# The pointwise convolutions of layer 0 turned by 64x64 tiles: both partition halves of a pair map written in PSUM

## The chip, the cores and the metric

One Trainium2 chip, all 8 cores. Each core computes one half (28 of 56 rows, with the halo it needs) of one of the four images; the cores exchange nothing. The metric is the device time of one launch in microseconds, taken on the slowest core. In the text PE is TensorE, DVE is VectorE, ACT is ScalarE; the last two move the results of PE out of PSUM.

## The reference

Four layers run one after the other on maps of 32 channels and 56x56 pixels. The change touches the end of layer 0 and the first step of layer 1:

```python
# layer 0, after window attention and a gated residual
for dw, ga, ba, pw, gb, bb in ((dw1, g1, b1, pw1, g2, b2), (dw2, g3, b3, pw2, g4, b4)):
    x = silu(bn(conv(x, dw, pad=1, groups=CH), ga, ba, 1e-05))   # depthwise 3x3
    x = silu(bn(conv(x, pw), gb, bb, 1e-05))                     # pointwise 1x1
# layer 1
for _ in range(3):
    t = relu(conv(x, w1) + b1)
    x = x + (conv(t, w2) + b2) / 3
x = relu(x)
```

Layer 2 is a 3x3 convolution with a norm and a local attention, layer 3 a feed-forward block with a piecewise activation. All of it is float32 on PE except the tables of layer 3.

## The kernel before

The program is one hand-ordered instruction list for each engine, tied together by counting semaphores (`S[...]`); no scheduler changes the order, so an engine does exactly what its block says, in that order.

From the end of layer 0 to the end of layer 1 a core holds its image as **pair maps**. Its rows are cut into an upper and a lower half, `h` = 0 and 1. A map `X[h]` or `HID[h]` has 64 partitions (two rows of 32 channels: a pair of rows) called `MAIN[h]`, and on the other 64 partitions (`NEXT[h]`) the same data moved by one pair. A 3x3 convolution then needs three column shifts with all 128 partitions as contraction: `conv_pairs` (L698) issues six matmuls of 128 rows by 64 columns of the array for one chunk, three for each half `h`, and the two halves use the two column halves of the array. Each map is worked in two chunks of pairs (`two_chunks`): 9 and 6 of 15, or 8 and 6 of 14. A chunk of 8 pairs is 8 x 56 = 448 columns, of 9 pairs 504, of 7 pairs 392, of 6 pairs 336.

The pointwise products (`conv1`, L522) take a flat map (`dw_map`, or `UB`, printed as plain_b), 128x128 weights that keep each half on its own 64 partitions, and leave one bank. From there the data has to reach `MAIN` and `NEXT` of two maps:

- After `pw1`, ScalarE makes one SiLU of 128 partitions into the flat `pw_map` (printed, like `dw_map`, as near_products), then ScalarE and DVE copy the pieces of it into `HID[0]` and `HID[1]` (`hidden`, L1413 and L1121: for DVE, three of 64 partitions and one of 32).
- After `pw2`, ScalarE writes `MAIN` of each half by a SiLU of 64 partitions (L1421) and DVE copies it to `NEXT` (L1128); `share_edges` (L1082) copies one pair over the seam between the halves.

All pair maps have one printed name, keys_and_wv_then_pairs. The order on PE around this is: `dw1` in two chunks, `pw1` in two, `dw2` in two, four matmuls of zeros that write banks 2 and 3 (L732, signal `x_banks`), `pw2` in two, then for each step of layer 1 `w1` in two chunks and `w2` in two. `w2` adds onto a seed (3x + b2) that ScalarE and DVE write into banks 2 and 3 (`seeded`, L1441 and L1146); before the change each of them writes both seeds right behind the hidden values of the first `w1` chunk (L1431 and L1136).

Of the kernel before, what the change touches and what calls it, by code (L numbers as in the profile page):

```python
# [52 lines left out]
STEPS = 3  # L53
# [134 lines left out]
def program(nc, d):  # L188
    ctx = ExitStack()
    with ctx:  # L190
# [183 lines left out]
        def copies_needed(t):  # L374
# [11 lines left out]
            prep_mm zero_qk2 prep_sb prep_done d23_w identb  # L386
            dw1_mm dw1_act pw1_mm x3_flat dw2_mm dw2_act pw2_mm
            x_main x_next0 x_next1 x_edge x_banks seed_act seed_dve l1_c1 hid_act hid_dve l1_c2 x_act x_dve xr_copy
# [119 lines left out]
        def _(pe):  # L508
# [12 lines left out]
            def conv1(src, pack, bk):  # L521
                return nc.tensor.matmul(psum[:, bk, 0:src.shape[-1]], pack, src, start=True, stop=True)  # L522
# [171 lines left out]
            def conv_pairs(maps, entries, pack, first, n, bk, onto_seed=False):  # L694
# [6 lines left out]
                return mm  # L701

            def x_wait(chunk):

                if chunk < L1_CHUNK + 2:
                    pe.wait_ge(S["x_main"], 2 * (chunk + 1))
                    pe.wait_ge(S["x_next0"], chunk + 1)
                    pe.wait_ge(S["x_next1"], chunk + 1)
                    if chunk % 2:
                        pe.wait_ge(S["x_edge"], (chunk + 1) // 2)  # L710
# [23 lines left out]
            mm.then_inc(S["x_banks"], 1)  # L734
            for k, (first, n) in enumerate(two_chunks(X_SPLIT[0], PAIRS)):
                pe.wait_ge(S["dw2_act"], k + 1)
                conv1(UB[:, in_chunk(first, n)], W["pw2"], 6 + k).then_inc(S["pw2_mm"], 1)


            for step in range(STEPS):  # L740
# [5 lines left out]
                for k, (first, n) in enumerate(two_chunks(X_SPLIT[step + 1], PAIRS)):  # L746
                    pe.wait_ge(S["hid_act"], L1_CHUNK + 2 * step + k + 1)
                    pe.wait_ge(S["hid_dve"], L1_CHUNK + 2 * step + k + 1)
# [238 lines left out]
        def _(dve):  # L987
# [98 lines left out]
            for k, (first, n) in enumerate(two_chunks(GATE_SPLIT, PAIRS)):  # L1086
# [29 lines left out]

            for k, (first, n) in enumerate(two_chunks(DW_SPLIT, HPAIRS)):
                dve.wait_ge(S["x3_flat"], k + 1)
                for h, kind in [(1, 0), (1, 1), (0, 1)] + [(1, 2)] * (k == 0):
                    dst, src, _ = hidden(h, kind, first, n, pw_map[:, in_chunk(first, n)])  # L1120
                    op = nc.vector.tensor_copy(dst, src)  # L1121
                op.then_inc(S["hid_dve"], 1)


            for k, (first, n) in enumerate(two_chunks(X_SPLIT[0], PAIRS)):
                for h in range(2):
                    dve.wait_ge(S["x_main"], 2 * (L1_CHUNK + k) + h + 1)
                    nc.vector.tensor_copy(x_next(h, first, n), x_main(h, first, n)).then_inc(S[f"x_next{h}"], 1)  # L1128
            share_edges(L1_CHUNK + 2)
            for step in range(STEPS):  # L1130

                for k, (first, n) in enumerate(two_chunks(H_SPLIT[step], HPAIRS)):
                    dve.wait_ge(S["l1_c1"], 2 * step + k + 1)
# [3 lines left out]
                    op.then_inc(S["hid_dve"], 1)  # L1137
                    if k == 0:
                        if step == 0:
                            dve.wait_ge(S["x_main"], 2 * (L1_CHUNK + 2))  # L1140
                            dve.wait_ge(S["x_banks"], 1)
                        else:
                            dve.wait_ge(S["x_dve"], 2 * step)
                        for m, (first, n) in enumerate(two_chunks(X_SPLIT[step + 1], PAIRS)):
                            dst, src, bias = seeded(1, first, n, 2 + m)
                            nc.vector.tensor_scalar(dst, src, float(STEPS), bias, ALU.mult, ALU.add  # L1146
                                                    ).then_inc(S["seed_dve"], 1)

# [177 lines left out]
        def _(act):  # L1326
# [78 lines left out]
            for k, (first, n) in enumerate(two_chunks(DW_SPLIT, HPAIRS)):  # L1405
                bn_silu(2, "b1", dw_map, k, first, n, 0, S["dw1_mm"], S["dw1_act"])
            for k, (first, n) in enumerate(two_chunks(DW_SPLIT, HPAIRS)):
                bn_silu(3, "b2", pw_map, k, first, n, 2, S["pw1_mm"], S["x3_flat"])

                act.wait_ge(S["x3_flat"], k + 1)  # L1410
                for kind in (0, 2) if k == 0 else (0,):
                    dst, src, _ = hidden(0, kind, first, n, pw_map[:, in_chunk(first, n)])
                    op = nc.scalar.copy(dst, src)  # L1413
                op.then_inc(S["hid_act"], 1)
            for k, (first, n) in enumerate(two_chunks(X_SPLIT[0], PAIRS)):
                bn_silu(4, "b3", UB, k, first, n, 4, S["dw2_mm"], S["dw2_act"])
            for k, (first, n) in enumerate(two_chunks(X_SPLIT[0], PAIRS)):
                act.wait_ge(S["pw2_mm"], k + 1)
                for h in range(2):
                    q = MAIN[h]  # L1420
                    nc.scalar.activation(x_main(h, first, n), pairs(psum[q, 6 + k, 0:n * SIDE]), ACT.Silu,  # L1421
                                         bias=V[q, VCOL["b4"]:VCOL["b4"] + 1], scale=V2[q, 5:6]
                                         ).then_inc(S["x_main"], 1)


            for step in range(STEPS):
                for k, (first, n) in enumerate(two_chunks(H_SPLIT[step], HPAIRS)):
                    act.wait_ge(S["l1_c1"], 2 * step + k + 1)
# [4 lines left out]
                    if k == 0:  # L1433
                        if step == 0:
                            act.wait_ge(S["x_main"], 2 * (L1_CHUNK + 2))
                            act.wait_ge(S["x_banks"], 1)
                        else:
                            act.wait_ge(S["x_act"], 2 * step)
                        for m, (first, n) in enumerate(two_chunks(X_SPLIT[step + 1], PAIRS)):
                            dst, src, bias = seeded(0, first, n, 2 + m)  # L1440
                            nc.scalar.activation(dst, src, ACT.Identity, bias=bias, scale=float(STEPS)  # L1441
                                                 ).then_inc(S["seed_act"], 1)
                if step == 0:
# [303 lines left out]
```

## Time and profile before

| what | value |
|---|---|
| device time, median of 3 runs | 150.77 us (150.62 to 151.09) |
| device time of the profiled execution | 150.82 us |
| its span on the slowest core (core 2), first to last instruction | 148.7 us |
| spans of all cores | 146.9 to 148.7 us |
| granted TensorE clock | 0.998 to 1.000 on every core |
| busy: PE, PE weight loads, DVE, ACT, POOL | 128.0, 68.5, 89.2, 71.5, 33.6 us |

The profile is of one execution. The 2.1 us between the span and the device time lie before the first and behind the last instruction. A clock of 1.00 in a row of the profile is 2.4 GHz.

### The profile page before, as it was taken

Reading aid. Unit: us, or ns where it says so; the run is one execution under the profiler, and the core shown is the slowest. Engines: PE = TensorE matmul, PEld = TensorE weight load, DVE = VectorE, ACT = ScalarE, POOL = GpSimd, SP = SyncE. Lnnn points to the kernel's source line nnn. Section 1 sums busy time; section 2 is a strip of 40 time slices with the busy share of each in tenths; the row PEclk is TensorE's granted clock in tenths of the full one; section 3 lists DMA queues with packets and bytes.
Section 4 is the critical chain, followed back from the end, with each engine's and each line's share of the span. In section 5 each row is a group of like instructions: output and inputs, shape, how many; then the busy total and the mean of one; then the engine's idle time right before and its main releaser. Section 6 shows DMA issues by size and latency. Waiting matters only on the chain.

```text
span 148.7 us, 3357 instructions; the slowest of 8 cores (146.9 to 148.7 us)
## 1 busy us (share of the span) xinstructions
PE 128.0 (86%) x1398; PEld 68.5 (46%) x1398; DVE 89.2 (60%) x204; ACT 71.5 (48%) x143; POOL 33.6 (23%) x48
## 2 busy tenths in 40 slices
PE   5996798997959598999998779999898899778791
PEld 3553576664414344444438655333435466132250
DVE  5379923267751267686846532938565943797951
ACT  3537850155281759685835275712103605954400
POOL 8528600000000000000004301600582103970300
PEclk9999999999999999999999999999999999999999
DMA  5899810000000000000000000000000000164001
GB/s 124 223 284 315 289 38 4 0 4 4 0 0 4 0 0 0 0 0 0 4 0 4 0 4 0 0 0 4 0 0 0 2 4 0 50 115 109 4 0 54
DMA packets 4510, 6.13 MB, mean 41 GB/s; under 512 B 768, under 2 KB 3344, under 8 KB 4496
## 3 DMA queue, kind: packets, MB, share of 16 engines
q1 hardware_dynamic: 4320, 5.91, 14.1%
q8 instruction: 11, 0.18, 0.5%
q10 hardware_dynamic: 176, 0.02, 0.1%
q14 instruction: 3, 0.02, 0.0%
HBM read 5.52 MB, written 0.40 MB: 40 GB/s over the span
## 4 chain that ended last, share of the span: by engine, by line
PE 56%; DVE 24%; ACT 7%; issue 4%; DMA 4%; SPq 2%; POOL 1%; DVEq 0%; ACTq 0%
PE psum L698 22%; DVE reached L1268 4%; PE psum L516 4%; PE psum L522 3%; DVE near_products L1202 3%; PE psum L903 3%; PE psum L763 2%; DMA weighted<-scratch 2%; PE psum L636 2%; PE psum L528 2%; DMA qk_weights<-qk 2%; PE psum L852 2%; SPq L422 1%; POOL weighted L485 1%; DVE weighted L1238 1%
## 5 line engine op out<-in xcount | busy, mean ns | idle before, releaser
L698 PE MATMUL psum<-keys_and_wv_then_pairs,w_w 128*64 128x392 f32 (+4 forms) x144 | 25.6, 506 | 2.1 <-DVE keys_and_wv_then_pairs L1128 1.5
L698 PEld LDWEIGHTS psum<-keys_and_wv_then_pairs,w_w 128*64 128x64 f32 x144 | 11.6, 135 | 15.8 <-issue 12.9
L903 PE MATMUL psum<-reached,act_tables 128*32 128x392 f16 (+2 forms) x288 | 14.4, 308 | 3.3 <-DVE reached L1268 3.2
L461 POOL COPY map_c<-keys_and_wv_then_pairs 32x392 f32<-32x392 f32 (+1 forms) x8 | 3.0, 370 | 63.0 <-DVE keys_and_wv_then_pairs L1157 62.6
L528 PE MATMUL psum<-idle_zeros 128*128 128x256 bf16 x91 | 14.5, 296 | 1.0 <-DVE table_warmer L989 1.0
L698 PE MATMUL psum<-keys_and_wv_then_pairs,w_dw 128*64 128x336 f32 (+2 forms) x48 | 8.6, 506 | 2.9 <-DVE keys_and_wv_then_pairs L1121 1.8
L528 PEld LDWEIGHTS psum<-idle_zeros 128*128 128x128 bf16 x91 | 8.3, 105 | 5.7 <-issue 3.1
L903 PEld LDWEIGHTS psum<-reached,act_tables 128*32 128x32 f16 x288 | 5.7, 95 | 9.9 <-DVE reached L1268 5.9
L1507 ACT ACTIVATE argument<-psum,vectors 128x392 f16<-128x392 f32 (+2 forms) x6 | 3.0, 532 | 14.8 <-PE psum L873 8.5
L495 POOL TENSOR_SCALAR above_first_break<-argument 128x392 f16<-128x392 f16 (+2 forms) x6 | 7.0, 1185 | 12.7 <-ACT argument L1507 12.7
L1136 DVE TENSOR_SCALAR keys_and_wv_then_pairs<-psum,vectors 64x392 f32<-64x392 f32 (+5 forms) x15 | 8.2, 547 | 2.2 <-PE psum L698 2.1
L1431 ACT ACTIVATE keys_and_wv_then_pairs<-psum,vectors 64x392 f32<-64x392 f32 (+5 forms) x15 | 7.8, 517 | 3.4 <-PE psum L698 3.2
L1451 ACT ACTIVATE keys_and_wv_then_pairs<-psum 64x392 f32<-64x392 f32 (+5 forms) x15 | 6.5, 435 | 4.5 <-PE psum L698 4.3
L698 PEld LDWEIGHTS psum<-keys_and_wv_then_pairs,w_dw 128*64 128x64 f32 x48 | 3.9, 135 | 7.3 <-issue 6.4
L1268 DVE TENSOR_SCALAR reached<-argument_copies,vectors 128x1568 f16<-128x1568 f16 (+2 forms) x12 | 7.0, 637 | 0.4 <-ACT argument_copies L1520 0.2
L1333 ACT ACT_TABLE_LOAD x5 | 6.4, 1283 | 1.7 <-PEq L1730 1.6
L1159 DVE TENSOR_SCALAR keys_and_wv_then_pairs<-psum 64x392 f32<-64x392 f32 (+3 forms) x10 | 5.0, 500 | 3.4 <-PE psum L698 3.3
L556 PE MATMUL psum<-keys_and_wv_then_pairs,x_windows 128*64 128x260 f32 x32 | 4.7, 441 | 1.2 <-ACT values L1367 1.1
L1527 ACT ACTIVATE reached<-argument_copies,vectors 128x1568 f16<-128x1568 f16 (+2 forms) x4 | 5.2, 1299 | 0.8 <-DVE argument_copies L1260 0.7
L852 PE MATMUL psum<-weighted,w_c 128*128 128x420 f32 x12 | 5.1, 533 | 0.2 <-POOL weighted L485 0.2
L1527 ACT ACTIVATE reached<-weighted,vectors 128x1568 f16<-128x1568 f16 x2 | 3.2, 1608 | 4.1 <-DMA weighted<-scratch 2.9
L763 PE MATMUL psum<-keys_and_wv_then_pairs,w_c 128*32 128x112 f32 (+1 forms) x144 | 4.8, 285 | 0.4 <-DVE keys_and_wv_then_pairs L1157 0.4
(195 smaller groups left out, 235.3 us busy)
## 6 DMA issues: line engine op xcount, KB each, us to landing
weighted<-scratch SPq DMA_DIRECT2D x8, 98.0 KB, 3.0
w_l<-pack_l SPq DMA_DIRECT2D x1, 576.0 KB, 10.0
w_dw<-pack_dw SPq DMA_DIRECT2D x2, 256.0 KB, 8.6
w_gate<-pack_gate SPq DMA_DIRECT2D x1, 464.0 KB, 8.2
x_windows<-xw SPq DMA_DIRECT2D x2, 196.0 KB, 3.0
x_parity<-xp SPq DMA_DIRECT2D x1, 392.0 KB, 4.8
near_products<-xq SPq DMA_DIRECT2D x1, 392.0 KB, 7.1
w_w<-pack_w SPq DMA_DIRECT2D x2, 192.0 KB, 8.6
```

The source lines that it names most:

```text
L495: nc.gpsimd.tensor_scalar(above[:, u, 0:n], xh[:, u, 0:n], BREAKS[0], None, ALU.is_ge).then_inc(S["above"], 1)
L528: nc.tensor.matmul(psum[:, bk, 0:IDLE], zeros[:, 0:128], zeros[:, :], start=True, stop=True)
L698: mm = nc.tensor.matmul(psum[MAIN[h], bk, 0:n * SIDE], w[:, x, h, :], maps[h][:, span(h, first, n, entries), x:x + SIDE], start=(x == 0 an ...
L763: mm = nc.tensor.matmul(psum[32 * j:32 * j + 32, C1_BANKS[k], 0:nr * HALF], c1_w[:, x, h, 32 * (1 - p):32 * (1 - p) + 32], X[h][:, r:r + n ...
L852: nc.tensor.matmul(psum[:, 6, 0:XW], W["v"], weighted[:, n, :], start=(n == V_ORDER[0]), stop=(n == V_ORDER[-1]), skip_group_check=True).t ...
L903: mm = nc.tensor.matmul(psum[32 * j:32 * j + 32, bk, 0:n], tab[:, coef, s, :], masks[:, u % 2, s, j, 0:n], start=(s == 0), stop=(coef == 0 ...
L1136: op = nc.vector.tensor_scalar(dst, src, bias, 0.0, ALU.add, ALU.max)
L1268: nc.vector.tensor_scalar(masks[:, u % 2, s, :, 0:n], argument_copies(u), vcol(f"t{s}"), None, ALU.is_ge).then_inc(S["mask_set"], 1)
L1333: nc.scalar.activation(warm[:, :], warm[:, :], func)
L1431: op = nc.scalar.activation(dst, src, ACT.Relu, bias=bias)
L1451: op = nc.scalar.activation(dst, src, ACT.Relu if step == STEPS - 1 else ACT.Identity, scale=1.0 / STEPS)
L1527: nc.scalar.activation(masks[:, u % 2, DVE_SETS, :, 0:n], argument_copies(u), ACT.Sign, bias=vcol(f"t{DVE_SETS}")).then_inc(S["sign_set"], 1)
```

## The change

The pointwise products are issued as matmuls of 64x64 (`turned`): the 64 partitions of half `h` go through the array twice, once to the partitions `MAIN[h]` and once, from one pair further on, to `NEXT[h]`. One bank then holds `MAIN` and `NEXT` of one half, and one SiLU of 128 partitions writes both into the pair map. The flat `pw_map` and the copies behind it go. What the copies left at zero at the outer edge is cleared by DVE (`hid_pad`, `x_pad`). The banks of layer 1's seeds are written by the products themselves, so one matmul of 64 columns takes the place of the four of 256. The first seeds of layer 1 move ahead of the hidden values of the first chunk. Ahead of all this, a third of DVE's copy into `NEXT[1]` of the first map goes to ScalarE.

```diff
+HID_TILES = [([("main", 0, 0, 8), ("next", 0, 1, 8)], [("main", 0, 1, 8), ("next", 0, 0, 8)]),
+             ([("main", 0, 8, 6), ("next", 0, 9, 6)], [("next", 0, 9, 6), ("main", 0, 10, 5), ("main", 5, 0, 1)])]
+X_TILES = [([("main", 1, 0, 7), ("next", 0, 0, 8)], [("main", 0, 1, 7), ("next", 0, 0, 8)]),
+           ([("main", 0, 7, 7), ("next", 0, 8, 6)],
+            [("main", 0, 8, 6), ("next", 1, 8, 6), ("main", 6, 0, 1)])]
+HID_ENTRIES = [[(0, 8), (6, 8)], [(8, 6), (0, 6)]]
+X_ENTRIES = [[(0, 8), (7, 8)], [(8, 7), (0, 7)]]
+PW1_BANKS, PW2_BANKS = [[2, 3], [6, 7]], [[1, 0], [4, 5]]
...
@@ tensor
+            def turned(src, pack, h, pieces, bk):
+                for own, at, pair, n in pieces:
+                    to = MAIN[h] if own == "main" else NEXT[h]
+                    q = MAIN[h]
+                    mm = nc.tensor.matmul(psum[to, bk, SIDE * at:SIDE * (at + n)], pack[q, q], src[q, in_chunk(pair, n)],
+                                          start=True, stop=True, skip_group_check=True)
+                return mm
...
                 pe.wait_ge(S["dw1_act"], k + 1)
-                conv1(dw_map[:, in_chunk(first, n)], W["pw1"], 2 + k).then_inc(S["pw1_mm"], 1)
+                for h in range(2):
+                    turned(dw_map, W["pw1"], h, HID_TILES[k][h], PW1_BANKS[k][h]).then_inc(S["pw1_mm"], 1)
...
-                pe.wait_ge(S["hid_act"], k + 1)
-                pe.wait_ge(S["hid_dve"], k + 1)
+                pe.wait_ge(S["hid_act"], 2 * (k + 1))
+                pe.wait_ge(S["hid_pad"], 1)
                 conv_pairs(HID, PAIRS, W["dw2"], first, n, 4 + k).then_inc(S["dw2_mm"], 1)
-            for bk in (2, 3):
-                for part in range(2):
-                    mm = nc.tensor.matmul(psum[:, bk, part * IDLE:(part + 1) * IDLE], zeros[:, 0:128], zeros[:, :],
-                                          start=(part == 0), stop=(part == 1), skip_group_check=True)
-            mm.then_inc(S["x_banks"], 1)
+            done = SIDE * X_SPLIT[0]
+            nc.tensor.matmul(psum[:, 3, done:512], zeros[:, 0:128], zeros[:, 0:512 - done], start=False, stop=True,
+                             skip_group_check=True).then_inc(S["x_banks"], 1)
...
-                conv1(UB[:, in_chunk(first, n)], W["pw2"], 6 + k).then_inc(S["pw2_mm"], 1)
+                for h in range(2):
+                    turned(UB, W["pw2"], h, X_TILES[k][h], PW2_BANKS[k][h]).then_inc(S["pw2_mm"], 1)
@@ vector
-                nc.vector.tensor_copy(x_next(1, first, n), x_main(1, first, n)).then_inc(S["x_next1"], 1)
+                m = n - n // 3
+                nc.vector.tensor_copy(x_next(1, first, m), x_main(1, first, m)).then_inc(S["x_next1"], 1)
...
+            for h in range(2):
+                dve.wait_ge(S["hid_act"], h + 1)
+                op = nc.vector.memset(HID[h][96 * h:96 * h + 32, (PAIRS - 1) * h, 1:1 + SIDE], 0.0)
+            op.then_inc(S["hid_pad"], 1)
+            for h in range(2):
+                dve.wait_ge(S["x_main"], 2 * L1_CHUNK + h + 1)
+                op = nc.vector.memset(X[h][MAIN[h], (XPAIRS - 1) * h, 1:1 + SIDE], 0.0)
+            op.then_inc(S["x_pad"], 1)
...
+                if step == 0:
+                    seed(0, 0, 0, X_SPLIT[1])
+                    share_edges(L1_CHUNK + 2)
+                    seed(0, 1, X_SPLIT[1], PAIRS - X_SPLIT[1])
@@ scalar
-                nc.scalar.copy(x_next(0, first, n), x_main(0, first, n)).then_inc(S["x_next0"], 1)
+                nc.scalar.copy(x_next(0, first, n), x_main(0, first, n))
+                act.wait_ge(S["x_main"], 2 * k + 2)
+                nc.scalar.copy(x_next(1, first + m, n - m), x_main(1, first + m, n - m)).then_inc(S["x_next0"], 1)
...
+            for k in range(2):
+                for h in range(2):
+                    at, n = HID_ENTRIES[k][h]
+                    act.wait_ge(S["pw1_mm"], 2 * k + h + 1)
+                    nc.scalar.activation(HID[h][:, at:at + n, 1:1 + SIDE], pairs(psum[:, PW1_BANKS[k][h], 0:n * SIDE]),
+                                         ACT.Silu, bias=vcol("b2"), scale=V2[:, 3:4]).then_inc(S["hid_act"], 1)
```

What follows are the instruction lists. On PE, from `pw1` to `pw2`, before (L522 is the pointwise product, L698 `dw2`):

```order
L522 MATMUL psum<-near_products,w_dw 128x504 [waits dw1_act,prep_done]
L522 MATMUL psum<-near_products,w_dw 128x336 [waits dw1_act]
L698 MATMUL psum<-keys_and_wv_then_pairs,w_dw 64x448 [waits hid_dve,hid_act,in_dw2]
L698 MATMUL psum<-keys_and_wv_then_pairs,w_dw 64x448 x5
L698 MATMUL psum<-keys_and_wv_then_pairs,w_dw 64x336 [waits hid_dve,hid_act]
L698 MATMUL psum<-keys_and_wv_then_pairs,w_dw 64x336 x5
L732 MATMUL psum<-idle_zeros 128x256 x4
L522 MATMUL psum<-plain_b,w_dw 128x448 [waits dw2_act]
L522 MATMUL psum<-plain_b,w_dw 128x336 [waits dw2_act]
```

And with the change (L717 is `turned`, L707 is `conv_pairs`, L755 the matmul of zeros):

```order
L717 MATMUL psum<-near_products,w_dw 64x448 [waits dw1_act,prep_done]
L717 MATMUL psum<-near_products,w_dw 64x448 x3
L717 MATMUL psum<-near_products,w_dw 64x336 [waits dw1_act]
L717 MATMUL psum<-near_products,w_dw 64x336 x2
L717 MATMUL psum<-near_products,w_dw 64x280
L717 MATMUL psum<-near_products,w_dw 64x56
L707 MATMUL psum<-keys_and_wv_then_pairs,w_dw 64x448 [waits hid_pad,hid_act,in_dw2]
...
L755 MATMUL psum<-idle_zeros 128x64
L717 MATMUL psum<-plain_b,w_dw 64x392 [waits dw2_act]
L717 MATMUL psum<-plain_b,w_dw 64x448
L717 MATMUL psum<-plain_b,w_dw 64x392
L717 MATMUL psum<-plain_b,w_dw 64x448
```

Two products of 128 columns of the array become nine of 64, and `dw2` now waits for ScalarE and for DVE's clearing, not for DVE's copies.

On DVE, from `pw1` to the first hidden values of layer 1, before (L1121 copies into `HID`, L1128 into `NEXT` of `X`, L1082 the edges, L1136 hidden values, L1146 seeds):

```order
L1121 COPY keys_and_wv_then_pairs<-near_products 64x8x56 [waits x3_flat]
L1121 COPY keys_and_wv_then_pairs<-near_products 64x8x56 x2
L1121 COPY keys_and_wv_then_pairs<-near_products 32x56
...
L1128 COPY keys_and_wv_then_pairs<-keys_and_wv_then_pairs 64x8x56 [waits x_main] x2
L1128 COPY keys_and_wv_then_pairs<-keys_and_wv_then_pairs 64x6x56 [waits x_main] x2
L1082 COPY keys_and_wv_then_pairs<-keys_and_wv_then_pairs 64x56 [waits x_main]
...
L1136 TENSOR_SCALAR keys_and_wv_then_pairs<-psum,vectors 64x7x56 [waits l1_c1]
L1136 TENSOR_SCALAR keys_and_wv_then_pairs<-psum,vectors 64x7x56
L1136 TENSOR_SCALAR keys_and_wv_then_pairs<-psum,vectors 32x56
L1146 TENSOR_SCALAR psum<-keys_and_wv_then_pairs,vectors 64x392 [waits x_banks,x_main]
```

And with the change (L1158 seeds, L1105 edges, L1170 hidden values):

```order
L1143 MEMSET keys_and_wv_then_pairs 32x56 [waits hid_act] x2
L1147 MEMSET keys_and_wv_then_pairs 64x56 [waits x_main] x2
L1158 TENSOR_SCALAR psum<-keys_and_wv_then_pairs,vectors 64x392 [waits x_banks,x_main]
L1105 COPY keys_and_wv_then_pairs<-keys_and_wv_then_pairs 64x56 [waits x_main]
L1105 COPY keys_and_wv_then_pairs<-keys_and_wv_then_pairs 64x56
L1158 TENSOR_SCALAR psum<-keys_and_wv_then_pairs,vectors 64x392 [waits x_banks,x_main]
L1170 TENSOR_SCALAR keys_and_wv_then_pairs<-psum,vectors 64x7x56 [waits l1_c1]
```

Eleven copies of DVE become four clearings of 56 columns, and both of its first seeds now stand ahead of the hidden values, with the edge copies between them.

On ScalarE, from `pw1` on, before (L1402 is the SiLU into a flat map, L1413 its copies, L1421 the SiLU of 64 partitions):

```order
L1402 ACTIVATE near_products<-psum,vectors,scaled_vectors 128x504 [waits pw1_mm]
L1413 COPY keys_and_wv_then_pairs<-near_products 64x8x56 [waits x3_flat]
L1413 COPY keys_and_wv_then_pairs<-near_products 32x56
L1402 ACTIVATE near_products<-psum,vectors,scaled_vectors 128x336 [waits pw1_mm]
L1413 COPY keys_and_wv_then_pairs<-near_products 64x5x56 [waits x3_flat]
...
L1421 ACTIVATE keys_and_wv_then_pairs<-psum,vectors,scaled_vectors 64x8x56 [waits pw2_mm]
L1421 ACTIVATE keys_and_wv_then_pairs<-psum,vectors,scaled_vectors 64x8x56
```

And with the change (L1441 and L1449 are the new SiLUs, L1432 the ones of the depthwise results, L1460 seeds):

```order
L1441 ACTIVATE keys_and_wv_then_pairs<-psum,vectors,scaled_vectors 128x8x56 [waits pw1_mm] x2
L1441 ACTIVATE keys_and_wv_then_pairs<-psum,vectors,scaled_vectors 128x6x56 [waits pw1_mm] x2
L1432 ACTIVATE plain_b<-psum,vectors,scaled_vectors 128x448 [waits dw2_mm]
L1432 ACTIVATE plain_b<-psum,vectors,scaled_vectors 128x336 [waits dw2_mm]
L1449 ACTIVATE keys_and_wv_then_pairs<-psum,vectors,scaled_vectors 128x8x56 [waits pw2_mm] x2
L1449 ACTIVATE keys_and_wv_then_pairs<-psum,vectors,scaled_vectors 128x7x56 [waits pw2_mm] x2
L1460 ACTIVATE psum<-keys_and_wv_then_pairs,vectors 64x392 [waits x_banks,x_main]
```

Each chunk has two SiLUs of 128 partitions in a row, and one seed stands ahead of the hidden values; the second stays behind the first three of them.

## Rows read from the trace of the kernel before

**Rows 1.** The page: busy time of PE, share of the span, instructions.

```profile
PE 128.0 (86%) x1398; PEld 68.5 (46%) x1398; DVE 89.2 (60%) x204; ACT 71.5 (48%) x143; POOL 33.6 (23%) x48
```

**Rows 2.** Two stretches: length, busy time of each engine, PE clock, DMA share, GB/s.

```profile
36.20:56.50 20.30, 16.55 (x84) 7.48 (x84) 10.23 (x34) 10.77 (x19) 0.00 (x0) 1.00 0.01 1
56.50:77.70 21.20, 20.96 (x120) 9.69 (x120) 14.87 (x29) 15.33 (x31) 0.00 (x0) 1.00 0.00 1
```

**Rows 3.** The chain that ended last, 35 to 57 us: start, length, what.

```profile
35.67 0.46 DVE keys_and_wv_then_pairs L1094
...
36.26 4.45 PE psum L698 x24
...
41.80 0.78 ACT near_products L1402
...
42.60 0.39 DVE keys_and_wv_then_pairs L1121
...
43.81 0.20 DVE keys_and_wv_then_pairs L1121
...
44.14 4.17 PE psum L698 x24
...
49.65 0.72 ACT keys_and_wv_then_pairs L1421
...
51.15 0.40 DVE keys_and_wv_then_pairs L1128
...
51.69 2.49 PE psum L698 x12
...
55.77 0.55 DVE psum L1146
...
56.56 5.46 PE psum L698 x31
```

**Rows 4.** Timeline, 40 to 60 us: start, length, engine, line, idle before and releaser.

```profile
40.65 1.68 PE L522 MATMUL psum<-near_products,w_dw 128*128 128x504 f32 x4
...
48.24 0.61 PE L732 MATMUL psum<-idle_zeros 128*128 128x256 bf16 x4
48.35 0.63 ACT L1402 ACTIVATE plain_b<-psum,vectors,scaled_vectors 128x336 f32<-128x336 f32 x1 [0.97 <-PE psum L698]
...
48.69 1.48 PE L522 MATMUL psum<-plain_b,w_dw 128*128 128x448 f32 x4
...
54.20 1.49 ACT L1431 ACTIVATE keys_and_wv_then_pairs<-psum,vectors 64x392 f32<-64x392 f32 x3 [1.77 <-PE psum L698]
54.20 1.57 DVE L1136 TENSOR_SCALAR keys_and_wv_then_pairs<-psum,vectors 64x392 f32<-64x392 f32 x3 [0.99 <-PE psum L698]
...
57.99 1.28 ACT L1333 ACT_TABLE_LOAD   x1
...
59.39 0.98 ACT L1451 ACTIVATE keys_and_wv_then_pairs<-psum 64x392 f32<-64x392 f32 x2
```

**Rows 5.** Groups by shape: busy time, mean ns of one, idle time before.

```profile
L1402 ACT ACTIVATE plain_b<-psum,vectors,scaled_vectors 128x448 f32<-128x448 f32 x1 | 0.7, 724 | 2.1 <-PE psum L698 2.1
...
L1397 ACT COPY keys_and_wv_then_pairs<-keys_and_wv_then_pairs 64x280 f32<-64x280 f32 x1 | 0.4, 424 | 1.1 <-DVE keys_and_wv_then_pairs L1091 1.1
L1094 DVE COPY keys_and_wv_then_pairs<-keys_and_wv_then_pairs 64x280 f32<-64x280 f32 x1 | 0.3, 330 | 0.0
...
L1098 DVE MEMSET near_qk_product<- 128x128 f32 x1 | 0.2, 165 | 0.0
L989 DVE MEMSET table_warmer<- 128x1 f32 x1 | 0.1, 59 | 0.0
```

**Rows 6.** Timeline: matmuls on 32 columns, and on 32 rows, of the array.

```profile
24.46 3.19 PE L636 MATMUL psum<-map_a,w_gate 128*32 128x196 f32 x72 [0.42 <-DVE map_a L1046]
...
125.20 0.34 PE L891 MATMUL psum<-argument,ident_and_copies_f 32*128 32x392 f16 x4 [0.35 <-ACT argument L1507]
```

**Rows 7.** Weight loads of L698, 36.2 to 47.9 us: ns min/median/max, starts.

```profile
L698 PEld LDWEIGHTS psum<-keys_and_wv_then_pairs,w_dw x48: 132/136/137, 36.2 to 47.6; 128*64 128x64 f32 x48
```

More of the change, by code:

```diff
@@ L701, in conv_pairs @@
                 return mm
+            def turned(src, pack, h, pieces, bk):
[5 more added lines that the diff above has]
+                return mm
             def x_wait(chunk):
-                if chunk < L1_CHUNK + 2:
+                if chunk < L1_CHUNK:
                     pe.wait_ge(S["x_main"], 2 * (chunk + 1))
@@ L709, in x_wait @@
                     if chunk % 2:
-                        pe.wait_ge(S["x_edge"], (chunk + 1) // 2)
+                        pe.wait_ge(S["x_edge"], 1)
+                elif chunk < L1_CHUNK + 2:
+                    pe.wait_ge(S["x_main"], 2 * (chunk + 1))
+                    pe.wait_ge(S["x_pad"], 1)
+                    if chunk % 2:
+                        pe.wait_ge(S["x_edge"], 2)
                 else:
@@ L746, in _ @@
                 for k, (first, n) in enumerate(two_chunks(X_SPLIT[step + 1], PAIRS)):
-                    pe.wait_ge(S["hid_act"], L1_CHUNK + 2 * step + k + 1)
-                    pe.wait_ge(S["hid_dve"], L1_CHUNK + 2 * step + k + 1)
+                    pe.wait_ge(S["hid_act"], 2 * L1_CHUNK + 2 * step + k + 1)
+                    pe.wait_ge(S["hid_dve"], 2 * step + k + 1)
                     pe.wait_ge(S["seed_act"], 2 * step + k + 1)
@@ L1114, in _, with seed @@
             nc.vector.tensor_copy(identb[:, :], ident[:, :]).then_inc(S["identb"], 1)
[L1117 to L1129, printed above, removed]
+            for h in range(2):
[6 more added lines that the diff above has]
+            op.then_inc(S["x_pad"], 1)
+            def seed(step, m, first, n):
+                if step == 0:
+                    dve.wait_ge(S["x_main"], 2 * (L1_CHUNK + m + 1))
+                    dve.wait_ge(S["x_banks"], 1)
+                else:
+                    dve.wait_ge(S["x_dve"], 2 * step)
+                dst, src, bias = seeded(1, first, n, 2 + m)
+                nc.vector.tensor_scalar(dst, src, float(STEPS), bias, ALU.mult, ALU.add).then_inc(S["seed_dve"], 1)
             for step in range(STEPS):
+                if step == 0:
+                    seed(0, 0, 0, X_SPLIT[1])
+                    share_edges(L1_CHUNK + 2)
+                    seed(0, 1, X_SPLIT[1], PAIRS - X_SPLIT[1])
                 for k, (first, n) in enumerate(two_chunks(H_SPLIT[step], HPAIRS)):
@@ L1137, in _ @@
                     op.then_inc(S["hid_dve"], 1)
[L1138 to L1143, printed above, removed]
+                    if k == 0 and step > 0:
                         for m, (first, n) in enumerate(two_chunks(X_SPLIT[step + 1], PAIRS)):
-                            dst, src, bias = seeded(1, first, n, 2 + m)
-                            nc.vector.tensor_scalar(dst, src, float(STEPS), bias, ALU.mult, ALU.add
-                                                    ).then_inc(S["seed_dve"], 1)
+                            seed(step, m, first, n)
                 last = step == STEPS - 1
@@ L1406, in _ @@
                 bn_silu(2, "b1", dw_map, k, first, n, 0, S["dw1_mm"], S["dw1_act"])
[L1407 to L1414, printed above, removed]
+            for k in range(2):
+                for h in range(2):
[3 more added lines that the diff above has]
+                                         ACT.Silu, bias=vcol("b2"), scale=V2[:, 3:4]).then_inc(S["hid_act"], 1)
@@ L1415, in _ @@
             for k, (first, n) in enumerate(two_chunks(X_SPLIT[0], PAIRS)):
                 bn_silu(4, "b3", UB, k, first, n, 4, S["dw2_mm"], S["dw2_act"])
-            for k, (first, n) in enumerate(two_chunks(X_SPLIT[0], PAIRS)):
-                act.wait_ge(S["pw2_mm"], k + 1)
+            for k in range(2):
                 for h in range(2):
[L1420 to L1423, printed above, removed]
+                    at, n = X_ENTRIES[k][h]
+                    act.wait_ge(S["pw2_mm"], 2 * k + h + 1)
+                    nc.scalar.activation(X[h][:, at:at + n, 1:1 + SIDE], pairs(psum[:, PW2_BANKS[k][h], 0:n * SIDE]),
+                                         ACT.Silu, bias=vcol("b4"), scale=V2[:, 5:6]).then_inc(S["x_main"], 1)
@@ L1426, in _, with seed @@
+            def seed(step, m, first, n):
+                if step == 0:
+                    act.wait_ge(S["x_main"], 2 * (L1_CHUNK + m + 1))
+                    act.wait_ge(S["x_banks"], 1)
+                else:
+                    act.wait_ge(S["x_act"], 2 * step)
+                dst, src, bias = seeded(0, first, n, 2 + m)
+                nc.scalar.activation(dst, src, ACT.Identity, bias=bias, scale=float(STEPS)).then_inc(S["seed_act"], 1)
             for step in range(STEPS):
+                if step == 0:
+                    seed(0, 0, 0, X_SPLIT[1])
@@ L1433, in _ @@
                     if k == 0:
[L1434 to L1438, printed above, removed]
                         for m, (first, n) in enumerate(two_chunks(X_SPLIT[step + 1], PAIRS)):
-                            dst, src, bias = seeded(0, first, n, 2 + m)
-                            nc.scalar.activation(dst, src, ACT.Identity, bias=bias, scale=float(STEPS)
-                                                 ).then_inc(S["seed_act"], 1)
+                            if m or step:
+                                seed(step, m, first, n)
                 if step == 0:
```

8 lines of the change are left out of this document (4 added, 4 removed).

## The prediction

> **What bounds the kernel now.** I read the page first: PE is busy 86% of the span [rows 1], but that is a mean over stages with different limits. So I read two stretches. From 56.5 us to 77.7 us, the rest of layer 1, PE is busy 20.96 of 21.20 us: PE sets the pace there. From 36.2 to 56.5 us, where the whole change lies, it is busy 16.55 of 20.30: some 3.75 us in which it waits for DVE and ScalarE. In both the granted clock is 1.00 and the DMA share 0.01 or less [rows 2], so no load can hold this stage, and whatever moves its end moves all that follows, each later stage being a chain that starts from the one before. Then I read the chain that ended last [rows 3]. It alternates: `dw1` on PE from 36.26, a SiLU at 41.80, DVE's four copies from 42.60 to 44.01, `dw2` on PE from 44.14, two SiLUs of 64 partitions from 49.65, a DVE copy to 51.55, `w1` from 51.69, hidden values and a seed on DVE to 56.32, and `w2` from 56.56. The timeline gives the products between them [rows 4].
>
> **The sum** follows the start of each PE stage.
>
> *Start of `dw1`.* DVE's copy of 504 columns takes 0.46 [rows 3], one of 280 takes 0.33 [rows 5]; so 336 take 0.36. The other 168 go to ScalarE beside it, which needs at most the 0.42 of its 280 columns [rows 5]. Start 36.26 less 0.04 to 0.10; I take 0.09: 36.17.
>
> *`pw1` by tiles.* Before, `pw1` starts at 40.65 and the SiLU 1.15 later; `pw2` at 48.69, and its SiLU 0.96 later [rows 3, 4]. A float32 column costs 4 clocks: between 56.56 and 77.7 the two 64-column halves of the array stream 12,096 columns each (three shifts of 784 or 840 per half), which is 20.2 us at 2.4 GHz, against 20.96 busy [rows 2]. The first chunk had 504 columns (0.84 us); now each of four tiles has 448 (0.75 us). No row shows 64x64 tiles. What rows show is that tiles which differ in columns run at once, with 64 columns of the array (the sum just made) and with 32: 72 instructions of 196 columns in 3.19 us, where one after another at 2 clocks per column and instruction they would take 11.8; and that tiles which differ in rows do: four of 392 columns in 0.34 us, where one after another they would take 0.65 [rows 6]. So I take all four at once: 1.0 us from start to SiLU, between the two excesses above. The lower bound is 0.96; from above, four tiles in a row would take 2.99. If only the two row halves took turns, nothing would be lost: half 1 would be ready 0.75 us after half 0, as long as ScalarE's first SiLU takes.
> `pw1` then starts at 40.56, the SiLU at 41.56.
>
> *The SiLUs and copies.* A SiLU of 128 x 448 takes 0.724 [rows 5]. Two in a row, with the chain's 0.02 between, end at 43.03. Before, one of 0.78 and the copies ended at 44.01. DVE then clears 32 x 56: a clearing of 128 columns takes 0.165 and one of 1 column 0.059 [rows 5], so one of 56 takes 0.11; with 0.03 to start it and the 0.13 that `dw2` took after DVE, `dw2` starts at 43.30 instead of 44.14. The new work is hidden: the second chunk's products stream until about 42.0, its two SiLUs (0.63 each) end at 44.3, and `dw2` needs them at 45.5. Gain so far 0.84.
>
> *`dw2` to `pw2`.* The first zero matmul stands 4.10 after the start of `dw2` [rows 3, 4], now at 47.40. It streams 3.92 of these, so a change of tile shape costs up to 0.18. Four zero matmuls took 0.45 to the product's start; now one of 64 columns takes 0.03, but from it to 64x64 tiles the shape changes once more, which I price by the same 0.18: `pw2` at 47.61. ScalarE is free at 43.30 + 4.21 + 0.63 = 48.14 [rows 4], before the product at 48.61.
> The Trainium skill ("TensorEngine Tiling (Array Packing)", Key Properties) says that changing the tiling mode drains TensorE; that speaks against this edit. The row's 0.18 agrees, and it is in the sum; without that rule the gain would be 0.18 more.
>
> *`pw2` to `w1`.* Two SiLUs of 0.724 from 48.61 end at 50.07, the clearing at 50.21, `w1` starts at 50.35 instead of 51.69. Gain 1.34. The edges are the cover to watch: the SiLUs of the second chunk (392 columns, 0.68 each) end at 51.47, but DVE's first seed, 0.55 [rows 3], is queued ahead of the edge copies and runs from 50.25, so it is over by then; the copies end at 51.9, and PE needs them when its first chunk has streamed, at 52.59. If the seed came over 0.7 us late, PE would wait.
>
> *`w1` to `w2`.* Before this took 4.87 (51.69 to 56.56): 2.51 to DVE's first hidden value, 1.57 for three of them [rows 4], then a seed of 0.55 and its 0.24 [rows 3]. With both DVE seeds and ScalarE's first one made earlier, in the 0.5 us or more when both engines would wait for `w1`, it is 2.51 + 1.57 + 0.14 = 4.22, and PE has streamed both chunks after 4.20. `w2` starts at 54.58: gain 1.98. ScalarE keeps its second seed there, so relative to `w2` its table load (1.28) and the values behind it stand as before or 0.05 later [rows 4]; its copy-out ended just in time for the next `w1`, so I take off 0.05.
>
> *After that* PE is the bound and the chain is the old one, shifted: 1.93 less. 150.82 - 1.93 = 148.89 for the profiled execution; the median before is 0.05 lower, so 148.85, and I say 148.9.
>
> **The rivals.**
>
> *Weight loads that don't hide (chance 0.05).* Each 64x64 product loads its weights anew: eight loads a chunk where there were two. A load of 64 columns takes 0.136 [rows 7]. If they stood between the matmuls, half 0 would come three loads later, 0.41, at `pw1` and at `pw2` (the loads of half 1 lie behind the first SiLU): 148.9 + 0.8 = 149.7. Against it: 24 such loads of `dw1`, 3.3 us in sum, lie inside 4.45 us of matmuls that stream for 4.2 [rows 3, 7]. The Trainium skill ("TensorE: Matmul & The Clock Gate", Part 3, The mechanism) says that a weight load overlaps matmuls in flight only when its row group differs; by it this rival would hold, for the two tiles of one half share their rows. These rows, where all tiles share all rows, disagree.
>
> *Tiles one after another (0.05), the slower side.* If a 64x64 float32 tile kept the array to itself, `pw1` would stream 4 x 448 and 4 x 336 columns, 5.23 us, and `dw2` would start at 45.9, 1.8 late; `pw2`, with 1680 and 1456 columns, another 5.23 us: `w1` at 55.6, 3.9 late, of which the seeds give back 0.65: 154.0. It decides for slower where a stage takes more than the 3.5 us between `pw1` and `dw2` before, that is where fewer than 1.5 tiles run at once. [rows 6] speak against it for rows and for columns, but for neither both ways in float32.
>
> *The gain is given back (0.06).* In layer 1 every start of `w1` and `w2` is tied to the last value of ScalarE or DVE by less than 0.1 us (0.09 between ScalarE's end at 60.37 and 60.48, where PE has streamed `w2`). If the new order made ScalarE's second seed or its table load late, PE would wait in step 0: at most the table load's 1.28, so 150.2, and more likely half of it. Against it: ScalarE's work from the `w1` result to the table load is one seed shorter than before.
>
> *Likeliest (0.84):* 148.9, its own range 148.3 to 149.5. Down: products out after 0.96 instead of 1.0 twice, and a shape change that costs nothing (0.25 in all), and the scatter of medians. Up: SiLUs or clearings 0.05 longer each, and 0.1 of load time.
>
> **How the numbers follow.** 8 in 10 are in 148.2 to 149.8: that takes the first rival in, and leaves out the serial tiles, part of the third rival, and the tails. A difference under 0.3%, 0.45 us, can't be told from none, so faster means under 150.3: the likeliest, the first rival and most of the third, 0.92; same 0.03; slower 0.05.
>
> **What would show it.** In the changed trace: four products of 448 columns at about 40.6 within some 1.0 us before the SiLU; no DVE copy between SiLU and `dw2`, only 0.1 us clearings; `dw2` near 43.3, `pw2` near 47.6, `w1` near 50.35, `w2` near 54.6 with no idle time of PE between `w1` and `w2`; then PE as dense as before. The prediction is wrong if the SiLU of half 1 waits for PE, if the edges or the seed come after PE is free, or if the later stages don't shift as a whole.

## The result, and the profile after

| | kernel before | changed kernel |
|---|---|---|
| device time, median of 4 runs | 150.93 us (150.62 to 151.16) | 149.21 us (148.92 to 149.68) |
| ratio | | 0.9874, 95% interval 0.9845 to 0.9903 |
| profiled execution: device time, span | 150.82, 148.7 us | 148.92, 146.8 us |
| again, in a later comparison | 150.96 us (10 executions) | 149.08 us (6 executions), ratio 0.9871 (0.9834 to 0.9907) |

The change makes the kernel 1.3% faster; 148.9 us was forecast, between 148.2 and 149.8. The ratios are those of the comparison, and differ a little from the quotient of the two medians (here 0.9886). Two slower executions are left out of the medians and ratios: one of 157.77 us of the kernel before, in the later comparison, and one of 239.66 us of a kernel further down (the seeds alone), in which the 72 matmuls of [rows 6] took 6.53 us instead of 3.19 although the records grant the full clock.

In the page of the changed kernel the slowest core is now core 0, PE is a little less busy, and DVE by 3.3 us:

```profile
span 146.8 us, 3401 instructions; the slowest of 8 cores (145.0 to 146.8 us)
PE 126.8 (86%) x1423; PEld 68.1 (46%) x1423; DVE 85.9 (59%) x197; ACT 71.6 (49%) x144; POOL 33.5 (23%) x48
```

The same two stretches as [rows 2], in the changed kernel (columns as there):

```profile
35.10:53.40 18.30, 16.04 (x109) 7.40 (x110) 7.13 (x27) 10.46 (x19) 0.00 (x0) 1.00 0.00 1
53.40:74.60 21.20, 21.02 (x122) 9.65 (x120) 14.63 (x28) 15.37 (x31) 0.00 (x0) 1.00 0.00 1
```

PE waits 2.3 us in the first where it waited 3.75. The second is cut at the same length as before, 21.20 us, and PE is as busy in it. So the place is right; the chain says which pieces went. Changed kernel, core 0 (start, length, what); these rows answer to [rows 3]:

```profile
33.15 0.68 DVE keys_and_wv_then_pairs L1114
...
34.58 0.34 DVE keys_and_wv_then_pairs L1118
34.92 0.24 issue
35.16 4.45 PE psum L707 x24
39.62 0.92 PE psum L717 x8
...
40.56 1.35 ACT keys_and_wv_then_pairs L1441 x2
...
41.98 0.12 DVE keys_and_wv_then_pairs L1143
...
42.23 4.17 PE psum L707 x24
46.40 0.14 PE psum L755
46.53 0.91 PE psum L717 x7
...
47.47 0.73 ACT keys_and_wv_then_pairs L1449
...
49.13 12.73 PE psum L707 x72
...
74.86 0.69 DVE keys_and_wv_then_pairs L1184
```

DVE's four copies between `pw1` and `dw2` are gone, and from `w1` on PE runs through in one piece (49.13, 72 instructions), where the old chain left it for DVE's hidden values and a seed.

Cores and executions start this part at different times, so from here on I compare one length, the **stage**: from DVE's first add into the pair map to its first copy-out of layer 1's last step. In the chain above it is 74.86 - 33.15 = 41.71 us. These are its ends in the kernel before:

```profile
34.24 0.68 DVE keys_and_wv_then_pairs L1091
...
77.97 0.69 DVE keys_and_wv_then_pairs L1157
```

That is 43.73 us: the stage became 2.02 us shorter. It is far steadier than the device time: read on all eight cores, it is 43.71 to 43.73 us before and 41.70 to 41.72 after.

### The profile page after: what moved, and what is told of

Its sections match the earlier page's. It is cut to its first block, busy times and chain, and to the rows that moved or that the text cites. A ratio compares the mean times of both kernels' runs of the same rounds, so it can differ in the third digit from the quotient of the medians.

```text
span 146.8 us, 3401 instructions; the slowest of 8 cores (145.0 to 146.8 us)
## 1 busy us (share of the span) xinstructions
PE 126.8 (86%) x1423; PEld 68.1 (46%) x1423; DVE 85.9 (59%) x197; ACT 71.6 (49%) x144; POOL 33.5 (23%) x48
## 4 chain that ended last, share of the span: by engine, by line
PE 57%; DVE 22%; ACT 7%; issue 4%; DMA 4%; SPq 2%; POOL 1%; DVEq 0%; ACTq 0%
PE psum L707 23%; DVE reached L1295 4%; PE psum L525 4%; DVE near_products L1229 3%; PE psum L926 3%; DMA weighted<-scratch 3%; PE psum L786 2%; PE psum L645 2%; PE psum L537 2%; PE psum L531 2%; SPq L431 2%; PE psum L875 2%; DMA qk_weights<-qk 1%; POOL weighted L494 1%; DVE weighted L1265 1%
## 5 line engine op out<-in xcount | busy, mean ns | idle before, releaser
L707 PE MATMUL psum<-keys_and_wv_then_pairs,w_w 128*64 128x392 f32 (+4 forms) x144 | 25.5, 506 | 1.3 <-DVE keys_and_wv_then_pairs L1147 1.1
L707 PEld LDWEIGHTS psum<-keys_and_wv_then_pairs,w_w 128*64 128x64 f32 x144 | 11.6, 135 | 14.5 <-issue 11.6
L707 PE MATMUL psum<-keys_and_wv_then_pairs,w_dw 128*64 128x336 f32 (+2 forms) x48 | 8.6, 506 | 2.2 <-DVE keys_and_wv_then_pairs L1118 1.1
L1170 DVE TENSOR_SCALAR keys_and_wv_then_pairs<-psum,vectors 64x392 f32<-64x392 f32 (+5 forms) x15 | 8.2, 548 | 2.3 <-PE psum L707 2.2
L707 PEld LDWEIGHTS psum<-keys_and_wv_then_pairs,w_dw 128*64 128x64 f32 x48 | 3.9, 136 | 6.2 <-issue 5.3
L1295 DVE TENSOR_SCALAR reached<-weighted,vectors 128x1568 f16<-128x1568 f16 x6 | 4.2, 750 | 1.6 <-DMA weighted<-scratch 1.6
```

Of the source, the lines that this page charges most:

```text
L707: mm = nc.tensor.matmul(psum[MAIN[h], bk, 0:n * SIDE], w[:, x, h, :], maps[h][:, span(h, first, n, entries), x:x + SIDE], start=(x == 0 an ...
L1170: op = nc.vector.tensor_scalar(dst, src, bias, 0.0, ALU.add, ALU.max)
L1295: nc.vector.tensor_scalar(masks[:, u % 2, s, :, 0:n], argument_copies(u), vcol(f"t{s}"), None, ALU.is_ge).then_inc(S["mask_set"], 1)
```

## The experiments

Each ratio is to the kernel before on the same chip.

**The seeds alone, on the kernel before.**

```diff
@@ vector
+                if step == 0:
+                    seed(0, 0, 0, X_SPLIT[1])
+                    seed(0, 1, X_SPLIT[1], PAIRS - X_SPLIT[1])
...
@@ scalar
+                if step == 0:
+                    seed(0, 0, 0, X_SPLIT[1])
```

DVE writes both seeds behind the edge copies, ScalarE the first of its two ahead of its hidden values; the old places of these seeds (not shown) go.

> The kernel before with one part of the change alone: layer 1's first seeds stand ahead of the hidden values (DVE both, behind the edge copies; ScalarE the first). 'Stage' is the time from the start of the first add of DVE into the pair map to the start of its first copy-out of layer 1's last step: 43.73 us in the kernel before, 41.71 in the changed one. Theory A (the gain is the sum of the chain's terms, each worth what the chain shows in its place): in the old order DVE's edge copies end at 53.22, so two seeds of 0.6 end at 54.5, 0.3 behind the w1 result at 54.20, and w2 starts only about 0.35 earlier: stage 43.4, ratio 0.998. Rival B (the seeds are an independent term and worth the same 0.57 to 0.65 anywhere): stage 43.1, ratio 0.996.

Ratio 0.9967 (0.9939 to 0.9996), which holds both 0.998 and 0.996. For its chain the kernel was profiled again:

> The same kernel as the one with the seeds alone (the kernel before, seeds ahead), for a profile: the first one fell on an execution in which every matmul took twice its time. Theory A: stage 43.4 us, w1 to w2 4.5 us (DVE's second seed ends 0.3 behind the w1 result). Rival B: stage 43.1, w1 to w2 4.3.

Its chain, and DVE's timeline:

```profile
33.53 0.67 DVE keys_and_wv_then_pairs L1091
...
50.97 4.45 PE psum L698 x24
...
55.51 8.40 PE psum L698 x48
...
76.92 0.69 DVE keys_and_wv_then_pairs L1163
```

```profile
52.11 0.39 DVE L1082 COPY keys_and_wv_then_pairs<-keys_and_wv_then_pairs 64x56 f32<-64x56 f32 x2
52.53 1.17 DVE L1137 TENSOR_SCALAR psum<-keys_and_wv_then_pairs,vectors 64x392 f32<-64x392 f32 x2
53.48 1.49 ACT L1450 ACTIVATE keys_and_wv_then_pairs<-psum,vectors 64x392 f32<-64x392 f32 x3 [1.16 <-PE psum L698]
53.73 1.57 DVE L1149 TENSOR_SCALAR keys_and_wv_then_pairs<-psum,vectors 64x392 f32<-64x392 f32 x3
```

Stage 43.39; `w1` to `w2` 4.54. DVE starts its hidden values at 53.73, when its seeds are done, and ScalarE at 53.48, when the `w1` result is there. So theory A holds, and B falls: alone the move is worth 0.34 us. In the changed kernel it is worth more (next run). There DVE starts the edge copies 0.85 us after `w1`, here, behind its copies into `NEXT`, 1.14 us after it; but the changed kernel also has one seed ahead of the edge copies, and how much each of the two gives was not tried.

**The seeds put back, on the changed kernel.**

```diff
-                    seed(0, 0, 0, X_SPLIT[1])
                     share_edges(L1_CHUNK + 2)
-                    seed(0, 1, X_SPLIT[1], PAIRS - X_SPLIT[1])
...
-                    if k == 0 and step > 0:
+                    if k == 0:
```

ScalarE's first seed (not shown) goes back in the same way.

> The changed kernel with the seeds put back behind the first hidden values on both engines. Theory A: between w1 and w2 the old 4.87 us come back instead of 4.30: stage 41.71 + 0.57 = 42.3, ratio to the kernel before 0.991. Rival B (the seeds' move gives nothing, because ScalarE's queue bounds step 0 anyway): stage 41.7 to 41.8.

Ratio 0.9917 (0.9885 to 0.9948). The old seam is back in its chain:

```profile
33.13 0.67 DVE keys_and_wv_then_pairs L1114
...
53.19 0.55 DVE psum L1158
...
53.98 8.40 PE psum L707 x48
...
75.42 0.69 DVE keys_and_wv_then_pairs L1182
```

`w1` (49.11) to `w2` is 4.87 as before, the stage 42.29. In the changed kernel the seeds are worth 0.58.

**The split copy undone.**

```diff
-                m = n - n // 3
+                m = n
...
-                nc.scalar.copy(x_next(1, first + m, n - m), x_main(1, first + m, n - m)).then_inc(S["x_next0"], 1)
```

> The changed kernel with the copy into the second half's shifted partitions wholly on DVE again, as before. The prediction gave the split 0.09 us. Theory A (ScalarE's signal reaches PE some 0.1 us later than DVE's, which eats it): stage 41.71 to 41.73, no difference. Rival: the split was worth its 0.09 and the missing part lies elsewhere: stage 41.80.

Ratio 0.9876 (0.9828 to 0.9924). In its chain the whole copy is 0.46, but PE starts 0.14 behind it, not 0.24:

```profile
33.21 0.67 DVE keys_and_wv_then_pairs L1114
...
34.63 0.46 DVE keys_and_wv_then_pairs L1118
35.09 0.14 issue
...
74.95 0.69 DVE keys_and_wv_then_pairs L1184
```

Stage 41.74: the split is worth 0.03 at most. Both engines end their parts of it by 34.92, and PE starts at 35.16. The 0.10 more than behind DVE alone fits ScalarE's signal; only the sum of signal and start is shown. The better version below agrees: with a smaller part, ScalarE ends at 35.14, DVE at 35.26, and PE starts at 35.40, again 0.14 behind DVE.

**The tiles by themselves.** The four products of the first `pw1` chunk are issued five times.

```diff
+                for again in range(4 if k == 0 else 0):
+                    for h in range(2):
+                        turned(dw_map, W["pw1"], h, HID_TILES[k][h], PW1_BANKS[k][h])
```

> The changed kernel in which the four 64x64 products of the first pw1 chunk (448 columns each, float32) are issued five times in place of once, with the same result; the extra work changes nothing else. It measures the tiles by themselves. Theory A (all four quadrants of the array run at once): each extra set takes 0.75 us, the SiLU comes 3.0 us later and the stage is 44.7. Rival B (the two row halves take turns): 1.5 us a set, stage 47.7. Rival C (one tile at a time): 3.0 us a set, stage 53.7.

One execution, 151.62 us. Its chain:

```profile
35.82 4.45 PE psum L707 x24
40.28 3.93 PE psum L717 x40
44.23 1.35 ACT keys_and_wv_then_pairs L1444 x2
```

From `dw1` to the SiLU it is 8.41 us, in the changed kernel 40.56 - 35.16 = 5.40. Four more sets took 3.01, 0.75 a set, which is what one tile of 448 columns streams. All four quadrants run at once, and B and C fall. Its weight loads lie inside the matmuls:

```profile
41.01 0.15 PEld L717 LDWEIGHTS psum<-near_products,w_dw 64*64 64x64 f32 x4 [0.22 <-issue]
41.39 0.15 PEld L717 LDWEIGHTS psum<-near_products,w_dw 64*64 64x64 f32 x4 [0.22 <-issue]
```

A product is recorded as two instructions, each with its load. The loads of four tiles run together in 0.15 us, once in 0.38 us, two such groups for a set. If they stood between the matmuls, a set would take 0.75 + 0.30 = 1.05 us, and it took 0.75. So the rule of the Trainium skill that the prediction weighed ("TensorE: Matmul & The Clock Gate", Part 3, The mechanism), that a load overlaps matmuls in flight only when its row group differs, does not hold here: two tiles of each set share their rows.

**One zero matmul for four, on the kernel before.**

```diff
-            for bk in (2, 3):
-                for part in range(2):
-                    mm = nc.tensor.matmul(psum[:, bk, part * IDLE:(part + 1) * IDLE], ...)
+            done = SIDE * (HPAIRS - DW_SPLIT)
+            nc.tensor.matmul(psum[:, 3, done:512], zeros[:, 0:128], zeros[:, 0:512 - done], start=False, ...)
```

> The kernel before with one part alone: in place of the four zero matmuls of 256 columns between dw2 and pw2 stands one of 176 columns (what pw1 left unwritten of bank 3). Theory A: from the start of dw2 to that of pw2 4.18 instead of 4.55 us, and all of it reaches the end of the stage: 43.36 instead of 43.73. Rival: ScalarE, which ends the SiLU of the second dw2 chunk at 4.84 after the start of dw2, becomes the wait, so that less than 0.2 is gained.

One execution, 150.74 us. Its chain:

```profile
33.74 0.68 DVE keys_and_wv_then_pairs L1089
...
43.64 4.17 PE psum L698 x24
...
47.99 0.80 PE psum L522 x2
...
77.14 0.69 DVE keys_and_wv_then_pairs L1155
```

In the chain `dw2` to `pw2` fell from 4.71 (44.14 to 48.85) to 4.35, and the stage is 43.40, 0.33 less. The rival falls.

**One product stage as before, on the changed kernel.** `pw1` as one product of 128x128, with its flat map and its copies.

```diff
-                for h in range(2):
-                    turned(dw_map, W["pw1"], h, HID_TILES[k][h], PW1_BANKS[k][h]).then_inc(S["pw1_mm"], 1)
+                conv1(dw_map[:, in_chunk(first, n)], W["pw1"], 2 + k).then_inc(S["pw1_mm"], 1)
...
+                bn_silu(3, "b2", pw_map, k, first, n, 2, S["pw1_mm"], S["x3_flat"])
```

> The changed kernel with one of its two pointwise stages as before: pw1 as one product of 128x128 a chunk, one SiLU into a flat map, and the copies by ScalarE and DVE into the pair maps; pw2, the seeds and the split copy stay changed. Theory A: from pw1 to dw2 the old 3.49 us come back for 2.68, and the zero matmul has 176 columns instead of 64 (0.05): stage 41.71 + 0.86 = 42.6, ratio to the kernel before 0.992. Rival B (the copies were half hidden, so that a part of the stage's gain came from elsewhere): stage under 42.3.

Ratio 0.9934 (0.9908 to 0.9960). Its chain:

```profile
33.63 0.68 DVE keys_and_wv_then_pairs L1113
...
35.64 4.45 PE psum L707 x24
...
41.17 0.78 ACT near_products L1433
...
43.52 4.17 PE psum L707 x24
...
76.22 0.69 DVE keys_and_wv_then_pairs L1185
```

Stage 42.59, 0.88 more than the changed kernel. Of this, 0.68 lies between the SiLU and `dw2` (43.52 - 41.17 = 2.35 for 1.67), 0.13 between `dw1` and the SiLU (5.53 for 5.40), where one product of 504 columns stands for tiles of 448, and 0.05 is the larger zero matmul. All that the copies cost in the chain was on the path. The same swap at `pw2` was not tried; its share, 0.33, is read from the chain alone.

**A better version.** The zero matmul goes ahead of `dw1`, and ScalarE takes 2 of 9 pairs.

```diff
+            nc.tensor.matmul(psum[:, 3, done:512], ..., start=True, stop=True, ...).then_inc(S["x_banks"], 1)
             idle(12, 0)
...
-                m = n - n // 3
+                m = n - n // 4
```

> The changed kernel with two further moves: the zero matmul of 64 columns stands ahead of dw1, in the idle matmuls, not between dw2 and pw2; and ScalarE takes 2 of 9 and 1 of 5 pairs of the shared copy, not 3 of 9. Theory A (the chain is exact to some 0.02 us): dw2 to pw2 4.10 instead of 4.23, and 0.05 off the start of dw1; stage 41.53 instead of 41.71; by the clock 0.1% faster than the changed kernel, which timing alone can't show. Rival: without the zero matmul the change of tile shape, from 128x64 to 64x64 directly, takes longer, and nothing is gained: stage 41.66 or more.

> The changed kernel itself, for the comparison with the better one on one chip and for a second reading of the ratio, which the stage's 2.02 us put at 0.9866; the first measurement gave 0.9874 (0.9845 to 0.9903). In the first profile the copies through DRAM in the last layer took 0.9 us longer than before. Theory A (chance, not the change): here the ratio stays within 0.985 to 0.989 and the tail from the end of layer 1 is again between 69.9 and 71.9 us. Rival: the change lengthens that tail: 71.0 or more on most cores.

Ratio 0.9857 (0.9830 to 0.9883), beside 0.9871 (0.9834 to 0.9907) for the changed kernel. The better one's chain:

```profile
33.44 0.68 DVE keys_and_wv_then_pairs L1114
...
35.40 4.45 PE psum L707 x24
...
42.46 4.17 PE psum L707 x24
46.64 0.91 PE psum L717 x7
...
75.00 0.69 DVE keys_and_wv_then_pairs L1184
```

Stage 41.56 (41.73 in the second profile of the changed kernel). This kernel leaves out a part of the computation, with all instructions and sizes kept: past column 448 of bank 3, by my reading, the seed of layer 1's last step is lost (a chunk of 9 pairs, 504 columns). A matmul that continues a sum adds onto what lies in PSUM only where the bank is marked as written. The products of `pw1`, which start anew in columns 0 to 447 of bank 3, came after the zero matmul, and the mark on the rest of the bank was gone. The mark was not tried by itself; the reading follows what the Trainium skill ("PSUM — Partial Sum Buffer", The four PSUM rules) says: where the mark is not set, such a matmul overwrites; and the first matmul of a group clears the marks over the whole bank in its quadrants, not only where it writes. In the next kernel the zero matmul follows those products, and nothing is left out.

```diff
+                    if k == 0 and h == 1:
+                        mm = nc.tensor.matmul(psum[:, 3, done:512], ..., start=False, stop=True, ...)
+                    mm.then_inc(S["pw1_mm"], 1)
```

It stands right behind the tiles of bank 3, ahead of their signal, and the waits of the seeds for `x_banks` go.

> As the better kernel, but the zero matmul of 64 columns stands right behind the four pw1 tiles of the first chunk, ahead of the signal of half 1, so that it comes after the products of bank 3 and before ScalarE reads that bank; seeds need no signal of their own. Theory A: half 1's signal comes some 0.2 us later, which ScalarE's first SiLU of 0.72 covers, and the rest is as in the better kernel: stage 41.56, against 41.73 in the changed one. Rival: two more changes of tile shape there push the second chunk's products, and with them ScalarE, back: stage 41.7 or more.

```profile
33.08 0.68 DVE keys_and_wv_then_pairs L1116
...
74.62 0.69 DVE keys_and_wv_then_pairs L1185
```

Stage 41.54, ratio 0.9852 (0.9813 to 0.9891), median 148.87 us of 6 runs. By the stage it beats the changed kernel by 0.17 to 0.19 us; by the device time the two can't be told apart.

## Why the prediction was right, and where its sizes were off

The mechanism was as told; some sizes were off, and their errors partly cancel: the stage gained 2.02 us where 1.93 was forecast. In us, by the chain and the timeline:

| step | before | forecast | measured |
|---|---|---|---|
| first add to `dw1` | 2.02 | 1.93 | 2.01 |
| `dw1` to `pw1` | 4.39 | 4.39 | 4.39 |
| `pw1` to the SiLU | 1.15 | 1.00 | 1.01 |
| SiLU to `dw2` | 2.34 | 1.74 | 1.67 |
| `dw2` to `pw2` | 4.55 | 4.31 | 4.23 |
| `pw2` to the SiLU | 0.96 | 1.00 | 1.01 |
| SiLU to `w1` | 2.04 | 1.74 | 1.66 |
| `w1` to the last step's copy-out | 26.28 | 25.68 | 25.73 |
| stage | 43.73 | 41.80 | 41.71 |

The starts of `pw1` and `pw2` in the changed kernel (39.55 and 46.46) are from its timeline, which also shows the edges and the first weight loads of `w2`:

```profile
39.55 1.60 PE L717 MATMUL psum<-near_products,w_dw 64*64 64x448 f32 x18
...
46.46 1.55 PE L717 MATMUL psum<-plain_b,w_dw 64*64 64x392 f32 x18
...
49.98 0.39 DVE L1105 COPY keys_and_wv_then_pairs<-keys_and_wv_then_pairs 64x56 f32<-64x56 f32 x2 [0.33 <-ACT keys_and_wv_then_pairs L1449]
...
53.39 0.23 PEld L707 LDWEIGHTS psum<-keys_and_wv_then_pairs,w_w 128*64 128x64 f32 x4 [0.49 <-issue]
```

- **Right:** the tiles at once (the five-fold products); the copies wholly on the path (`pw1` as before); the zero matmuls; the clearings of 0.10 to 0.12; the edges, copied by 50.37 and wanted when PE has streamed its first chunk, at 51.37 (an estimate: 49.13 and the 2.24 us that 448 columns stream in three shifts); that the seeds no longer hold `w2`; and every later step shifted as a whole.
- **Gain too high, the split copy:** 0.09 forecast, 0.01 measured. I took DVE's 0.13 to PE for ScalarE's too; with ScalarE in the wait it is 0.24.
- **Gain too high, the seeds:** 0.65 forecast from `w1` to `w2`, less 0.05 later; 0.58 by the seeds put back. `w2` starts some 0.03 behind its first load, at 53.42, 4.29 after `w1` where 4.22 was forecast; by the chain PE runs through, so its own stream takes this long, not the 4.20 that I counted from the columns.
- **Gain too low, two SiLUs in a row:** I put 0.02 between them. They overlap: 1.35 for two of 0.72 each, so 0.09 less than their sum, at both places. The Trainium skill ("ScalarE: Activation LUTs", What ACT_TABLE_LOAD costs) says that back-to-back ACTIVATEs overlap by about 93 ns; the trace agrees.
- **Gain too low, the second change of shape:** a cost of 0.18 forecast. From the zero matmul (46.33) to the tiles is 0.13, of which 0.03 is streaming, and the better kernel, without it, gains 0.12 there in the chain. My 0.18 was not all a change of shape: from `w1` to `w2` the shape stays the same, and PE still took 0.09 more than the 4.20 that its columns stream.
- **A reading too strong:** I set 3.3 us of weight loads against 4.45 us of matmuls. The loads of two tiles run together, so they cover about half of that. The conclusion stands: 12 pairs of 0.17 us, 2.0 us by this estimate, don't fit into the 0.25 us between 4.45 and 4.2 either.

The rivals fell: loads that don't hide and serial tiles by the five-fold products, the gain given back by PE's unbroken piece from 49.13.

**Time against stage.** The median fell by 1.72 us in the first comparison and 1.88 in the second, the stage by 2.02. In the first profile it looked as if 0.9 us of waiting had grown in layer 3, where a map goes through DRAM: from its issue to DVE's first use of it took 132.85 - 125.93 = 6.92, before 135.05 - 129.02 = 6.03. The span behind the end of the stage, over the eight cores, is 70.0 to 71.0 us in the profile of before, 70.0 to 71.9 and 70.0 to 71.4 in the two of the changed kernel, but also 70.0 to 71.9 with the seeds alone and 70.3 to 71.6 with the one zero matmul, which have the old product stages. So that part scatters by up to 2 us from core to core without the new product stages, and they need not be its cause. What makes it scatter was not tried.

## What to carry to other kernels

Where a small matmul is followed by copies that only move its result to other partitions, TensorE can write it there: the array has columns to spare for a contraction of 64, and four 64x64 float32 tiles cost nearly what one 128x128 product does (1.01 us for 0.96 from start to SiLU at `pw2`, 448 columns). Look what stands in the queues before moving work ahead: the move of the seeds gave 0.34 us with the copies in DVE's queue and 0.58 without them. And where the device time scatters by 0.3%, cut the trace at two fixed instructions: this stage repeated to 0.04 us over all cores of both profiles of the changed kernel (41.70 to 41.74).

## What the runs showed of the hardware

- Two SiLUs of 128 x 448 back to back on ScalarE took 1.35 us, though each is recorded with 0.72.
- PE started 0.24 us after a pair of copies by DVE and ScalarE that ended together, and 0.14 after one by DVE alone.
- Twenty 64x64 float32 products of 448 columns, five in each quadrant of the array, took 3.93 us in the chain with all their weight loads; each further set of four took 0.75 us, what one tile streams.
